# A recommendation tower on eight cores: the rows of six of its 32 fields by one-hot products of whole tables instead of gathers

**Trace summary.** The page is one execution under the profiler, slowest core; times in us unless marked ns, Lnnn a source line. Parts: engine busy times, 40 slices in busy tenths (PEclk is TensorE's granted clock), DMA queues, the critical chain, the costliest instruction groups (busy, mean ns, idle before and its releaser), DMA issues.

```text
span 93.0 us, 1170 instructions; the slowest of 8 cores (89.3 to 93.0 us)
## 1 busy us (share of the span) xinstructions
PE 61.1 (66%) x252; PEld 30.3 (33%) x252; DVE 52.3 (56%) x77; ACT 46.8 (50%) x347; POOL 68.7 (74%) x98
## 2 busy tenths in 40 slices
PE   0000015386097968399999766998779959897781
PEld 0000002230023512278523222432264244491570
DVE  0000001030607294995299999999997996987011
ACT  0500011130024114396099999999789589781430
POOL 2487778989989898998989007999999999991000
PEclk9999999999999999855559999999995799999999
DMA  0469999999999999401010000000000000000000
GB/s 10 86 186 362 339 286 316 319 332 367 303 294 315 319 302 289 101 18 28 14 33 17 14 0 0 4 4 0 0 0 0 0 0 4 0 7 0 0 0 0
DMA packets 4793, 10.85 MB, mean 117 GB/s; under 512 B 1713, under 2 KB 2354, under 8 KB 4786
## 3 DMA queue, kind: packets, MB, share of 16 engines
q1 hardware_dynamic: 2930, 9.72, 32.2%
q0 software_dynamic: 1024, 1.05, 5.3%
q10 hardware_dynamic: 832, 0.01, 0.5%
HBM read 10.78 MB, written 0.00 MB: 116 GB/s over the span
## 4 chain that ended last, share of the span: by engine, by line
ACT 33%; PE 20%; issue 20%; DMA 9%; another core or an unknown queue 8%; DVE 7%; POOL 1%; DVEq 0%; ACTq 0%
ACT prod L410 28%; PE left L304 9%; DMA rows<-in_tbl,ids_sb 7%; DVE prod L354 5%; PE left L282 4%; ACT x_stat L401 3%; DMA ids_sb<-in_ids 3%; PE left L327 2%; PE turned L262 2%; PE turned L318 2%; DVE z L367 1%; POOL rows L235 1%; ACT zT L397 1%; PE turned L335 1%
## 5 line engine op out<-in xcount | busy, mean ns | idle before, releaser
L354 DVE TENSOR_TENSOR prod<-left,rows 128x1024 f32<-128x1024 f32 (+3 forms) x36 | 37.2, 1040 | 30.1 <-issue 22.7
L304 PE MATMUL left<-w,x_stat 64*128 64x512 f32 (+4 forms) x174 | 45.5, 617 | 7.7 <-issue 3.8
L410 ACT ACTIVATE prod<-prod 128x64 f32<-128x64 f32 x160 | 38.6, 246 | 5.2 <-issue 2.7
L235 POOL DMA_INDIRECT rows<-in_tbl,ids_sb x32 | 30.5, 954 | 8.0 <-issue 6.1
L247 POOL TENSOR_TENSOR prod<-prod 128x384 f32<-128x384 f32 (+5 forms) x38 | 26.4, 716 | 6.6 <-DVE prod L354 5.1
L410 ACT ACTIVATION_READ_ACCUMULATOR prod<-prod 128x1 f32 x160 | 30.4, 190 | 0.0
L304 PEld LDWEIGHTS left<-w,x_stat 64*128 64x128 f32 x174 | 20.4, 234 | 23.9 <-issue 12.4
L262 PE MATMUL turned<-ident,rows 128*128 128x128 f32 x16 | 6.5, 409 | 18.1 <-issue 17.8
L367 DVE TENSOR_REDUCE z<-prod 128x12 f32<-128x192 f32 (+9 forms) x36 | 17.5, 491 | 1.4 <-POOL prod L247 1.4
L401 ACT COPY x_stat<-turned 128x128 f32<-128x128 f32 x16 | 4.1, 258 | 27.5 <-PE turned L262 12.0
L262 PEld LDWEIGHTS turned<-ident,rows 128*128 128x128 f32 x16 | 2.6, 163 | 29.3 <-issue 23.6
(11 more groups left out here) (16 smaller groups left out, 8.1 us busy)
## 6 DMA issues: line engine op xcount, KB each, us to landing
w<-in_W SPq DMA_DIRECT2D x8, 736.0 KB
w<-in_W SPq DMA_DIRECT2D x2, 704.0 KB
w<-in_W_top SPq DMA_DIRECT2D x1, 1024.0 KB
rows<-in_tbl,ids_sb POOLq DMA_INDIRECT x32
w<-in_W_top SPq DMA_DIRECT2D x1, 512.0 KB
w<-in_W SPq DMA_DIRECT2D x1, 448.0 KB
w<-in_W SPq DMA_DIRECT2D x1, 192.0 KB
b<-in_b_top ACTq DMA_DIRECT2D x1, 2.0 KB, 2.2
```

The lines of the kernel that those rows point to most:

```text
L235: nc.gpsimd.indirect_dma_start(rows[:, f, :], None, tables[f][:, :], bass.IndirectOffsetOnAxis(ap=ids_sb[:, f:f + 1], axis=0),).then_inc(f ...
L304: last = nc.tensor.matmul(left[:, s % RING, bank, k:k + count, :].rearrange("p n e -> p (n e)"), x, w[at, DIM * place:DIM * (place + count ...
L354: nc.vector.tensor_tensor(out.rearrange("p h n e -> p h (n e)"), factor.rearrange("p h n e -> p h (n e)"), fields.unsqueeze(1).broadcast_t ...
L410: last = nc.scalar.activation(terms, terms, ACT.Copy, accum_out=z[:, col:col + 1])
```

**Timings so far.**

| what | value |
|---|---|
| time, median of 3 runs | 94.01 us (93.67 to 95.17) |
| the profiled execution's own time | 94.81 us |
| its span on the slowest core (core 1); the eight cores | 93.0 us; 89.3 to 93.0 us |
| busy on core 1: PE, DVE, ACT, POOL | 61.1, 52.3, 46.8, 68.7 us |
| the 22 pauses on POOL | 11.1 us busy, 506 ns each |
| DMA | 10.85 MB; the engines full from about 9 to 37 us |
| granted TensorE clock, mean of core 1, core 7 | 0.927, 0.962 |

**Computes.**

```python
e = jnp.stack([tbl_0[ids[:, 0]], ..., tbl_31[ids[:, 31]]], axis=1)      # 1024 x 32 x 64, float32
idx_i, idx_j = np.triu_indices(32, k=1)
left = jnp.einsum('bpd,pde->bpe', e[:, idx_i, :], W)                    # W: 496 x 64 x 64
z = jnp.sum(left * e[:, idx_j, :], axis=-1)                             # 1024 x 496
h = jnp.concatenate([z, dense_ctx], axis=1)
h = jnp.maximum(h @ W_top1 + b_top1, 0.0)                               # 512 x 512
h = jnp.maximum(h @ W_top2 + b_top2, 0.0)                               # 512 x 256
y = h @ W_top3                                                          # 256 x 1
```

**Modification.** The rows of fields 31 to 26 are no longer gathered. Their six tables are loaded whole, ahead of W on the same queue: partition r holds the 8 rows 8r to 8r + 7. VectorE casts the six columns of ids to float, TensorE spreads each over the partitions (a product with the identity), and VectorE compares it with the row numbers: a one-hot tile of 125 partitions x 8 x 128 samples for each field. Eight products of 64 columns, added in PSUM, give the field's rows, and ScalarE copies them to their place, two fields at a time. GpSimd gathers the other 26 fields and pauses ahead of the last 16 of them. It no longer waits for all gathers before its first fold. In blocks 14 to 10 ScalarE sums three pairs of a bank (at most; VectorE the rest) instead of one.

```diff
-PAUSED, PAUSE = 22, 470
+PICKED = 6
+CHUNK, CHUNKS = 8, 125
+SPLIT = 112
+HOT_RING = 3
+PAUSED, PAUSE = 16, 470
+FIRST_PICKED = FIELDS - PICKED
 def act_share(block):
-    return 1 if block >= 10 else 3 if block > FOLD_BLOCK else 2
+    return 3 if block > FOLD_BLOCK else 2
...
+        banks = left[:, :, :, :, :].rearrange("p r h n e -> p (r h) (n e)")
+        spread = [banks[0:CHUNKS, 4, :], banks[0:CHUNKS, 5, :], turned[0:CHUNKS, 0, :, :].rearrange("p n b -> p (n b)")]
+        found = [banks[:, k, 0:2 * DIM] for k in (2, 3, 4)]
...
         # SyncE
             sp.dma_start(ids_sb[:, :], ids).then_inc(ids_in, 16)
+            for n in range(PICKED):
+                table = tables[FIELDS - 1 - n].rearrange("(r q) d -> r q d", q=CHUNK)
+                sp.dma_start(whole[0:SPLIT, n, :, :], table[0:SPLIT, :, :]).then_inc(whole_in[n], 16)
+                sp.dma_start(whole[SPLIT:CHUNKS, n, :, :], table[SPLIT:CHUNKS, :, :]).then_inc(whole_in[n], 16)
             for n, (first, end) in enumerate(W_LOADS):
         # GpSimd
+            nc.gpsimd.iota(numbers[:, :], pattern=[[1, CHUNK]], base=0, channel_multiplier=CHUNK,
+                           allow_small_or_imprecise_dtypes=True).then_inc(numbers_made, 1)
             pool.wait_ge(ids_in, 16)
-            for f in reversed(range(FIELDS)):
+            for f in reversed(range(FIRST_PICKED)):
                 if f < PAUSED:
                     nc.gpsimd.memset(pause[:, f, :], 0.0)
                 nc.gpsimd.indirect_dma_start(
                     rows[:, f, :], None, tables[f][:, :],
                     bass.IndirectOffsetOnAxis(ap=ids_sb[:, f:f + 1], axis=0),
                 ).then_inc(fields_in[f // 2], 16)
-            for m in range(BLOCKS):
-                pool.wait_ge(fields_in[m], 32)
         # TensorE, turn_fields
-                pe.wait_ge(fields_in[m], 32)
+                if 2 * m >= FIRST_PICKED:
+                    pe.wait_ge(picked, BLOCKS - m)
+                else:
+                    pe.wait_ge(fields_in[m], 32)
         # TensorE, ahead of the first step
             pe.wait_ge(ident_made, 1)
+            pe.wait_ge(ids_cast, 1)
+            for n in range(PICKED):
+                nc.tensor.matmul(spread[n // 2][:, ROWS * (n % 2):ROWS * (n % 2) + ROWS],
+                                 ids_f[:, PICKED - 1 - n:PICKED - n].broadcast_to([PART, CHUNKS]), ident[:, :], start=True, stop=True).then_inc(spread_ready, 1)
+            for n in range(PICKED):
+                pe.wait_ge(hot_made, n + 1)
+                pe.wait_ge(whole_in[n], 32)
+                at = DIM * (1 - n % 2)
+                for q in range(CHUNK):
+                    last = nc.tensor.matmul(found[n // 2][:, at:at + DIM], hot[0:CHUNKS, n % HOT_RING, q, :], whole[0:CHUNKS, n, q, :],
+                                            start=(q == 0), stop=(q == CHUNK - 1), skip_group_check=True)
+                last.then_inc(found_ready, 1)
         # VectorE, ahead of the first step
+            dve.wait_ge(ids_in, 16)
+            nc.vector.tensor_copy(ids_f[:, :], ids_sb[:, FIRST_PICKED:FIELDS]).then_inc(ids_cast, 1)
+            dve.wait_ge(numbers_made, 1)
+            for n in range(PICKED):
+                dve.wait_ge(spread_ready, n // 2 * 2 + 2)
+                if n >= HOT_RING:
+                    dve.wait_ge(found_ready, n - HOT_RING + 1)
+                nc.vector.tensor_tensor(hot[0:CHUNKS, n % HOT_RING, :, :],
+                                        spread[n // 2][:, ROWS * (n % 2):ROWS * (n % 2) + ROWS].unsqueeze(1).broadcast_to([CHUNKS, CHUNK, ROWS]),
+                                        numbers[0:CHUNKS, :].unsqueeze(2).broadcast_to([CHUNKS, CHUNK, ROWS]),
+                                        ALU.is_equal).then_inc(hot_made, 1)
         # ScalarE, ahead of the first step
+            for n in range(0, PICKED, 2):
+                f = FIELDS - 2 - n
+                act.wait_ge(found_ready, n + 2)
+                nc.scalar.copy(rows[:, f:f + 2, :].rearrange("p f d -> p (f d)"), found[n // 2]).then_inc(picked, 1)
```

More of the change, by code:

```diff
@@ L162, in sem @@
             return ctx.enter_context(nc.semaphore(name))
+        assert all(tables[f].shape[0] == CHUNK * CHUNKS for f in range(FIRST_PICKED, FIELDS))
         ids_sb = sb("ids_sb", [PART, FIELDS], INT32)
+        ids_f = sb("ids_f", [PART, PICKED])
+        numbers = sb("numbers", [PART, CHUNK])
+        whole = sb("whole", [PART, PICKED, CHUNK, DIM])
+        hot = sb("hot", [PART, HOT_RING, CHUNK, ROWS])
         rows = sb("rows", [PART, FIELDS, DIM])
@@ L191, in build @@
         y_acc = turned[0:1, 1 - y_bank, 0, :]
-        ids_in = sem("ids_in")
-        fields_in = [sem(f"fields_in{m}") for m in range(BLOCKS)]
+        banks = left[:, :, :, :, :].rearrange("p r h n e -> p (r h) (n e)")
+        spread = [banks[0:CHUNKS, 4, :], banks[0:CHUNKS, 5, :], turned[0:CHUNKS, 0, :, :].rearrange("p n b -> p (n b)")]
+        found = [banks[:, k, 0:2 * DIM] for k in (2, 3, 4)]
+        ids_in, ids_cast, numbers_made = sem("ids_in"), sem("ids_cast"), sem("numbers_made")
+        whole_in = [sem(f"whole_in{n}") for n in range(PICKED)]
+        spread_ready, hot_made, found_ready, picked = sem("spread_ready"), sem("hot_made"), sem("found_ready"), sem("picked")
+        fields_in = [sem(f"fields_in{m}") for m in range(FIRST_PICKED // 2)]
         w_in = [sem(f"w_in{n}") for n in range(len(W_LOADS))]
```

**Outcome.** The kernel now needs 17.9% more time.

The kernel takes 110.78 us (median of 4 runs, 110.20 to 111.15) against 94.48 us before: the ratio is 1.179, with a 95% interval of 1.159 to 1.199. A kernel's runs fall into a faster and a slower state, and the ratios given in this document compare runs in the faster one alone. The eight cores, within 3.7 us of each other before (89.3 to 93.0 us), now lie 26 us apart.

The account below looks back on a forecast made before the run. It took late-landing rows, then full VectorE and ScalarE with GpSimd's late-starting folds, to bound the kernel. Taking 4.5 us from the first stretch and 1 us from the second off 94.0 us gave 88.5 us, range 85 to 92.5.

Parts of the forecast that it names:

- The step that failed: TensorE ahead of block 15: 48 small products at most 0.245 us each, 12 us together, from 12 products taking 2.94 us.
- block 15 turned at 16 to 17 us: First stretch: the work added ahead of block 15 has it turned at about 16 to 17 us instead of 12.1.
- rows that had not landed: First stretch: a block can't be turned before its rows have landed; block 8's copy runs only at 34.72 us.
- the blocks do follow faster: After block 15 blocks follow back to back, about 13 us to block 8, which starts near 30 us instead of 34.7.
- the folds started 6 us earlier (10 were forecast): GpSimd's folds, 26.4 us, start about 10 us earlier and stop holding VectorE; 1 us counted from the second stretch.
- The 1.5 MB of tables: Tables ahead of W: some 5 us of the DMA queue, charged nothing because W runs far ahead of its use.
- The chance of slower: Whole kernel: slower by over 2% was given 0.10, within 2% 0.12, faster by over 2% 0.78.
- cold products: Strongest contrary case: tables and 48 cold products keep block 15 until about 24 us, W comes late, saturated stretch 3 us later: 97 us.

**Why the prediction was wrong.**

**The main cause.** The 48 small products that find the rows stand ahead of every block on TensorE. They took 11.5 us on one core, about 20 us on the other three of its die, and 25 to 36 us on the four cores of the other die. The three cores with 20 us ended at 93.7 to 96.3 us (89.3 to 89.9 us before); on the other die cores 1 and 3, with 36 us, ended at 109.2 and 108.6 us, and they set the time. Put alone into the old kernel, with no tables and no compares and with all gathers left, 48 products of as many columns took it from 94.5 to 108.9 us (one run); the change took it to 110.8 us.

**The step that failed.** The prediction took at most 0.245 us for a product, from 12 products of the last layers that took 2.94 us, so 12 us in all and block 15 turned at 16 to 17 us. That rate was TensorE's late in the kernel, at a granted clock of 1.00. Core 7 is the one core that kept it in the profiled run: its products took 11.45 us, block 15 followed at 17.6 us, and it ended at 83.2 us where it had ended at 89.3. In the three other runs one or two other cores of that die ended at 79.9 to 83.3 us, so that which core is spared is chance. For the rest the term was mis-sized twice.

First by the clock. On core 4 a record of the products comes every 0.213 us, on core 7 every 0.213 us up to 7.3 us and every 0.111 us from 7.4 us on. Those are the levels of 1.2 and 2.4 GHz. Core 7's first clock record, at 7.3 us, grants 1.00, after 4 us of products almost without a gap; core 4 has no clock record before 43 us, so that the 1.00 that the windows print for it there isn't borne out by its products. Cores 5 and 6 rose like core 7, waited 1.6 and 1.1 us ahead of the second field's products, and were back at 0.50 from 9.5 and 10.3 us. At the lower level the 48 products take 20.4 us instead of 11.5: 9 us. The Trainium skill, in "TensorE: Matmul & The Clock Gate", Part 1, says that the array runs at 1.2 GHz after idling and at 2.4 GHz once it has been kept busy. The two paces, 0.213 and 0.111 us, agree with that, and so does core 7. Core 4 doesn't: it had products without a gap from 4.0 to 27.3 us and kept 0.213 us to the end. Nor does the old kernel with the products alone, in which cores 0 to 3 kept 0.213 us through 20.7 us of them without a gap. No run here shows why.

Then by a hold on one die. On cores 0 to 3 the products came late beyond that: the last pair of rows was copied at 30.1 to 41.9 us, against 17.5 to 27.3 us on cores 4 to 7. The timeline of core 1 after the change (start, length, idle before):

```profile
17.04 0.29 PEld L322 LDWEIGHTS left<-whole,hot 125*128 125x128 f32 x1 [0.48 <-issue]
...
17.77 0.26 PE L322 MATMUL left<-whole,hot 125*128 125x64 f32 x1 [1.02 <-issue]
17.79 0.29 PEld L322 LDWEIGHTS left<-whole,hot 125*128 125x128 f32 x1 [0.46 <-issue]
...
18.53 0.27 PE L322 MATMUL left<-whole,hot 125*128 125x64 f32 x1 [0.49 <-issue]
```

These products belong to one sum and wait for no semaphore among themselves. Up to 16.3 us a record had come every 0.213 us; now the weight loads start at 17.04 and 17.79 us and the products at 17.77 and 18.53 us, some 0.75 us apart. TensorE's signals are later still. The trace holds all six signals by which core 1 tells that a field's products are done. They come at 14.07, 28.09, 34.09, 38.63, 41.71 and 41.87 us, which is 2.4 to 17.6 us after the recorded end of the field's last product; on core 7 that lag is 0.01 us. The ends of products are modelled, so the work itself may have been late; but the last two signals come 0.16 us apart, with eight products between them that take 1.8 us at the faster pace, so there at least the signal was late. VectorE has three one-hot tiles and makes its fifth and sixth compare only after the second and third signal, so the lag also holds up the products behind these compares, which start at 29.47 and 35.47 us:

```profile
28.19 1.22 DVE L413 TENSOR_TENSOR hot<-turned,numbers 125x1024 f32<-125x1024 f32 x1 [12.80 <-remote]
34.19 1.22 DVE L413 TENSOR_TENSOR hot<-turned,numbers 125x1024 f32<-125x1024 f32 x1 [4.78 <-remote]
```

Four causes that suggest themselves are ruled out. It isn't the tables: with W held back until all tables had signalled, by 15 us, the last pair came at 41.7 us. It isn't the stream of W: held back until the products were done, it left the kernel at 115.0 us. It isn't what the products read: with products of the identity in the old kernel, block 15 came at up to 39.7 us. And it isn't the clock: core 3 had a granted clock of 1.00 and 0.111 us a record when its first step of 2.2 us came, at 12.7 us. Why the work of one die is held stays open.

**What the waits seemed to say.** The chain of core 1 gives 34% of its span to "another core or an unknown queue", and ScalarE's copies wait for "remote". Read with the table loads in mind, that looks like a DMA. The producer was TensorE on the same core: the copies start 0.02 to 0.03 us after its signals (28.12 after 28.09 us, 38.65 after 38.63, 41.89 after 41.87). On core 7, where the signals are prompt, the same waits carry TensorE's name. The trace before had such a wait too, and the prediction read it as rows that had not landed: block 8, copied at 34.72 us on core 1. It had been turned there by 32.26 us, the signal came at 34.42 us, and the other seven cores copied it at 31.7 to 32.5 us. So some 2.2 us of the wait that the change was to remove were not the rows' to give back.

**The steps that held.** With fewer gathers the blocks do follow faster. On core 7, where block 15 came at 17.6 us, the rest took 65.6 us, against 76.8 us before, and the folds started 6 us earlier (10 were forecast). With one product of eight left in, the cores of the die that isn't held ended at 81.1 to 81.7 us, against 89.0 to 93.8 us in the kernel before on the same chip. On core 1 the stretch from block 15's copy to the end shrank as well, from 80.4 to 67.1 us, but that shows little: its gathers had all ended before block 15 began. The 1.5 MB of tables were not the cost: their last packets started by 12.7 us on every core. The chance of slower was 0.10, and the way named for it, cold products that keep block 15 until about 24 us and give 97 us, is what happened on core 4 (block 15 at 27.6 us, span 96.3). It should have been the likeliest case, since the rate in the sum came from a stretch at the higher clock. The hold that set the time was not among the ways named.

**What to carry to other kernels.**

Price new instructions of TensorE by rows from the stretch where they will stand: in the first microseconds a product took 0.43 us at the lower clock that takes 0.22 us at the higher one, and 48 of them ahead of everything else are a serial term. Read all cores before settling on a story: the time is that of the slowest, and here the same program ended at 83 and at 109 us. Where the profile names an unknown queue, look up who gives the signal, when it came and when its work ended, and who ends the same wait on another core, before blaming a DMA.

**What the runs showed of the hardware.**

In every profiled run one die (cores 0 to 3 in the kernels before and after, 4 to 7 in the experiments) keeps fewer semaphore records than the other: in the kernel after 832 to 967 a core against 1480 to 1482, in the kernel before 815 to 1047 against 1376 to 1379. Nearly all that is missing are records of landed DMA transfers: in the kernel after, core 1 has 264 of these and core 7 902, while of the engines' own signals they have 568 and 579.

On that die TensorE's signals lag the recorded ends of its work: by 2.4 to 17.6 us on core 1 of the kernel after, by 1.0 to 17.8 us on core 5 when W waited for the tables, and by 7.8 us for the first turned block on core 7 of the old kernel with the products alone. On cores 4 to 7 of the kernel after, the same signals lag by 0.01 us. 96 records of products held block 15 until 28 to 40 us in the old kernel, where the other die had it at 24 us. Even 156 fills of VectorE, which nobody waits for, took the old kernel from 93.8 to 94.5 us up to 97.8 and 99.1 us, with core 5 or 7 of that die the slowest. The odd cores suffer most: in the kernel after cores 1 and 3 ended some 10 us behind cores 0 and 2.

These runs suggest that something that the engines of a core share fills up on that die. That it is the writing of the records fits the missing records and the steps of 0.75 us, but it is argued and not shown: no run here was without records, and none read a counter of such stalls. That the path of the signals themselves fills up isn't ruled out either. If it is the records, part of the 110.8 us is a cost of being recorded. The Trainium skill, in "NOTIFIC — the notification-queue block", section 7.1, says that this block's internal pipeline holds its producers back rather than lose a record inside the block, and that a counter there would show an engine throttled by it. No run here shows that.
